# Attention scores from float16 pairs, two heads in an array pass, in an attention and feed-forward kernel

### Which function is being tuned?

```python
# x: (16, 512, 256) float32; E = 256, 16 heads of D = 16, latent width 128, hidden width 1024
def attn(x):
    q = (x @ wq).reshape(B, T, H, D)
    lat = x @ w_down
    k = (lat @ wk_up).reshape(B, T, H, D)
    v = (lat @ wv_up).reshape(B, T, H, D)
    q, k = _apply_rope(q, cos, sin), _apply_rope(k, cos, sin)
    scores = jnp.einsum('bqhd,bkhd->bhqk', q, k) * scale
    scores = jnp.where(allowed, scores, finfo.min)      # pages of 64: own page and those before
    out = jnp.einsum('bhqk,bkhd->bqhd', softmax(scores), v)
    return out.reshape(B, T, E) @ wo
def ffn(x):                                             # w1, w2, h1, h2, w3 are ternary
    h = silu(tlin(x, w1, s1)) * tlin(x, w2, s2)
    h = gelu(tlin(h, h1, sh1))
    h = gelu(tlin(h, h2, sh2))
    return tlin(h, w3, s3)
x = x + layernorm(attn(layernorm(x)))
x = x + layernorm(ffn(layernorm(x)))
```

### What was edited?

From batch 2 on, on the branch `fast`, q and k are split into a float16 part and what is left of it (with factors of 8 and 1/8), and three of their products are stacked in the rows: 48 rows of a head, four of the mask, and two of the negated maxima make 54 of 64 rows, so that an array pass holds two heads. Batches 0 and 1 keep the float32 stacks; their heads are taken in the order 0, 2, 1, 3 too. The forms go to the stacks through a DRAM tensor. The look at the weights takes three sums of squares more.

```diff
+HEAD_AT = (0, 2, 1, 3)
+ROWS16 = 3 * D
+ROW16_MAX = ROWS16 + TT
+            def spread16(b):
+                ...
+                for which, stack, order, done in ((0, k16, (0, 1, 0), k16_in), (1, q16, (0, 1, 2), q16_in)):
+                    tiles, count = ((k_forms, 2), (q_forms, 3))[which]
+                    for n in range(2):
+                        sp.wait_ge(left_made, 4 * (b - 2) + 2 * which + n + 1)
+                        sp.dma_start(forms_dram[which, 0:count, n].rearrange("f p t -> p f t"),
+                                     tiles[:, n, :, :]).then_inc(wrote16[which], 16)
+                    sp.wait_ge(wrote16[which], 32 * (b - 1))
+                    for j, form in enumerate(order):
+                        for side in range(2):
+                            at = side * P // 2 + j * D
+                            src = forms_dram[which, form].rearrange("n (d s g) t -> s (n d) g t", s=2, g=H // 2)
+                            sp.dma_start(stack[at:at + D, :, :], src[side]).then_inc(done, 16)
+            def make_near(b, n):                     # ScalarE, ahead of the first hidden layer's tiles
+                act.wait_ge(rotated, 4 * b + n + 1)
+                ...
+                nc.scalar.mul(near, rot16[:, n % 2, :], NEAR).then_inc(near_made, 1)
+                nc.scalar.mul(far, rot16[:, n % 2, :], 1.0 / NEAR).then_inc(near_made, 1)
+            def make_left(b, n):                     # VectorE
+                dve.wait_ge(near_made, 8 * (b - 2) + 2 * n + 2)
+                ...
+                nc.vector.scalar_tensor_tensor(out=left_, in0=rot16[:, n % 2, :], scalar=NEAR, in1=near, op0=ALU.mult,
+                                               op1=ALU.subtract).then_inc(left_made, 1)
+            def rotate16(b, n):                      # rotate() into two buffers instead of four
+                ...
+                if n >= 2:
+                    dve.wait_ge(near_made, 8 * (b - 2) + 2 * (n - 1))
+                if n >= 2 or not first16(b):
+                    dve.wait_ge(left_made, 4 * (b - 2) + n - 1)
+                ...
+            def split_max(b, half_):                 # three small VectorE operations, twice a batch
+                ...
@@ VectorE, head
                 if turns:
-                    rotate(p, 0)
-                    rotate(p, 1)
+                    turn(p, 0)
+                    turn(p, 1)
+                if split:
+                    make_left(p, 0)
+                    make_left(p, 1)
                 if a is not None:
                     attn_stats(a)
                 if turns:
-                    rotate(p, 2)
+                    turn(p, 2)
                 if a is not None:
                     add_attn(a)
+                if split:
+                    make_left(p, 2)
                 for m in range(CUT):
                     taken(f, fast, 1, m)
                     if turns and m == 0:
-                        rotate(p, 3)
+                        turn(p, 3)
+                    if split and m == 2:
+                        make_left(p, 3)
@@ TensorE, scores (max_scores likewise, with most=0)
+            def stacks(hh, g, split, most):
+                if split:
+                    rows, at = slice(hh // 2 * P // 2, hh // 2 * P // 2 + ROW16_MAX + 2 * most), NG * (hh % 2) + g
+                    return k16[rows, at, :], q16[rows, at, :]
+                rows = slice(hh * QUAD, hh * QUAD + ROW_MAX + most)
+                return k32[rows, g, :], q32[rows, g, :]
                 for h in range(2):
-                    quad = 2 * (u % 2) + h
-                    rows = slice(quad * QUAD, quad * QUAD + ROWS)
-                    last = nc.tensor.matmul(ps[:, bank + h, 0:n], k32[rows, g, k * P:(k + 1) * P], q32[rows, g, k * P:T],
+                    k_rows, q_rows = stacks(HEAD_AT[2 * (u % 2) + h], g, split, 1)
+                    last = nc.tensor.matmul(ps[:, bank + h, 0:n], k_rows[:, k * P:(k + 1) * P], q_rows[:, k * P:T],
                                             start=True, stop=True)
@@ TensorE, max_scores
+                if u == 0 and split:
+                    pe.wait_ge(rows16_in, 64)
+                    pe.wait_ge(k16_in, READS16 * (b - 1))
+                    pe.wait_ge(q16_in, READS16 * (b - 1))
@@ VectorE, check_scales
+                dve.wait_ge(proj_in, 64)
+                for n, w in enumerate((wq_sb[:].rearrange("p k n -> p (k n)"), wd_sb[:].rearrange("p k n -> p (k n)"),
+                                       wk_sb[:])):
+                    nc.vector.tensor_tensor(term[:, 0, 0:w.shape[1]], w, w, ALU.mult).then_inc(scales_seen, 1)
+                    ...
```

More of the change, by code:

```diff
@@ L41 @@
 ROW_MAX = ROW_MASK + TT
-ROWS = ROW_MAX + 1
 MOVES = 16 * D // 2
+HEAD_AT = (0, 2, 1, 3)
+ROWS16 = 3 * D
+ROW16_MAX = ROWS16 + TT
+UNIT = 1024.0
+NEAR = 8.0
+FAR = -60000.0
+READS16 = 16 * 6
+BOUNDS = (300.0, 3.1, 4.8)
 SLOT_BANKS = (2, 6, 0)
@@ L92, in program @@
         tmp = sb("tmp", [P, 2, T])
+        rot16 = turning[:, 0:2 * T].rearrange("p (n t) -> p n t", n=2)
+        forms = turning[:, 2 * T:15 * T // 2].bitcast(F16)
+        k_near, k_forms, q_forms = (forms[:, 0:T], forms[:, T:5 * T].rearrange("p (n f t) -> p n f t", n=2, f=2),
+                                    forms[:, 5 * T:11 * T].rearrange("p (n f t) -> p n f t", n=2, f=3))
+        q16, k16 = (both[:, :, :].rearrange("p g t -> p (g t)").bitcast(F16).rearrange("p (g t) -> p g t", t=T)
+                    for both in (q32, k32))
+        mt16 = mt[:, :].bitcast(F16)[:, 0:P]
+        consts16 = hid_b[:, 1, :].bitcast(F16).rearrange("p (c t) -> p c t", c=2)
         consts = hid_b[:, 0, :].bitcast(BF16).rearrange("p (c t) -> p c t", c=2)
@@ L131, in program @@
         mrow_in = [sem(f"mrow_in{n}") for n in range(2)]
+        mrow16_in = [sem(f"mrow16_in{n}") for n in range(2)]
+        wrote16 = [sem(f"wrote16_{n}") for n in range(2)]
+        near_made, left_made, k16_in, q16_in, rows16_made, rows16_out, rows16_in, max_split = (
+            sem(n) for n in ("near_made", "left_made", "k16_in", "q16_in", "rows16_made", "rows16_out", "rows16_in",
+                             "max_split"))
         x_in, xr_in, out_done = (sem(n) for n in ("x_in", "xr_in", "out_done"))
@@ L185, in max_bank, with halves, first16 @@
             return 4 + 2 * pair if f is not None or u % 2 == 0 else 2 * pair
+        def halves(b, fast):
+            return bool(fast) and not (isinstance(b, int) and b < 2)
+        def first16(b):
+            return isinstance(b, int) and b == 2
         def later(b):
@@ L236, in reload_x, with save_rows, set_rows16, max_rows16 @@
                 sp.dma_start(x1n[:], batch(x, b)).then_inc(xr_in, 16)
+            def save_rows():
+                sp.wait_ge(rows16_made, 2)
+                for c in range(2):
+                    sp.dma_start(rows_dram[c], consts16[ROW_MASK:QUAD, c, :]).then_inc(rows16_out, 16)
+            def set_rows16():
+                sp.wait_ge(rows16_out, 32)
+                for c, rows in enumerate((q16, k16)):
+                    for at in (ROWS16, P // 2 + ROWS16):
+                        sp.dma_start(rows[at:at + D, :, :],
+                                     rows_dram[c].unsqueeze(1).to_broadcast([D, H // 2, T])).then_inc(rows16_in, 16)
+            def spread16(b):
+                if first16(b):
+                    sp.wait_ge(av_done, STEPS * b)
+                    set_rows16()
+                for which, stack, order, done in ((0, k16, (0, 1, 0), k16_in), (1, q16, (0, 1, 2), q16_in)):
[10 more added lines that the diff above has]
+                            sp.dma_start(stack[at:at + D, :, :], src[side]).then_inc(done, 16)
+            def max_rows16(b, half_):
+                sp.wait_ge(mT_sb, 2 * b + half_ + 1)
+                for part in range(2):
+                    for i in range(2):
+                        rows = 2 * part * QUAD + half_ * QUAD + i * D
+                        groups = slice(NG * i + 2 * half_, NG * i + 2 * half_ + 2)
+                        sp.dma_start(q16[ROW16_MAX + part::P // 2, groups, :].rearrange("p g (t q) -> p (g t) q", q=P),
+                                     mt16[rows:rows + D, :]).then_inc(mrow16_in[half_], 16)
             def spread(b, f):
@@ L250, in max_rows @@
                 sp.wait_ge(mT_sb, 2 * b + half_ + 1)
-                sp.dma_start(q32[ROW_MAX::QUAD, 2 * half_:2 * half_ + 2, :].rearrange("p g (t q) -> p (g t) q", q=P),
-                             mt[half_ * QUAD:(half_ + 1) * QUAD, :]).then_inc(mrow_in[half_], 16)
+                for i in range(2):
+                    rows = half_ * QUAD + i * D
+                    sp.dma_start(q32[ROW_MAX + i * QUAD::2 * QUAD, 2 * half_:2 * half_ + 2, :].rearrange(
+                        "p g (t q) -> p (g t) q", q=P), mt[rows:rows + D, :]).then_inc(mrow_in[half_], 16)
             def store(b):
@@ L279, in head @@
                             load_chunk(c + SLOTS)
-                if p is not None:
```

(69 more changed lines are left out.)

104 lines of the change are left out of this document (76 added, 28 removed).

### What did one profiled run look like?

One profiled execution on the slowest core, in us unless ns is written; L12 is line 12 of the kernel. 1 busy time (PEld: TensorE's weight loads), 2 busy tenths in 40 slices (PEclk: granted clock), 3 DMA queues, 4 the chain that ended last, 5 costly groups with the idle time before them and its releaser, 6 DMA issues.

```text
span 2351.7 us, 36488 instructions
## 1 busy us (share of the span) xinstructions
PE 2245.4 (95%) x13600; PEld 1044.8 (44%) x13600; DVE 1466.3 (62%) x2901; ACT 1009.0 (43%) x1499; POOL 76.8 (3%) x80
## 2 busy tenths in 40 slices
PE   5959999999999999999999999999999999999988
PEld 2333544444454444444444444444444444444444
DVE  5563766657576675766667576666757666574543
ACT  3434435263543535344253534425353443535432
POOL 1000000000000000000000000000000000000000
PEclk8766999999999999999999999999999999999999
DMA  3220000000000000000000000000000000000000
GB/s 130 74 87 19 19 20 24 5 28 19 28 19 10 29 9 28 19 28 19 10 26 12 28 19 28 19 9 25 14 28 19 28 19 1 31 16 19 1 10 11
DMA packets 43342, 58.20 MB, mean 25 GB/s; under 512 B 4144, under 2 KB 32176, under 8 KB 43184
## 3 DMA queue, kind: packets, MB, share of 16 engines
q1 hardware_dynamic: 42544, 54.75, 6.9%
q10 hardware_dynamic: 640, 1.05, 0.1%
HBM read 30.10 MB, written 8.39 MB: 16 GB/s over the span
## 4 chain that ended last, share of the span: by engine, by line
PE 83%; issue 7%; DVE 6%; ACT 1%; ACTq 1%; DMA 1%; POOL 0%; DVEq 0%; POOLq 0%
PE ps L912 44%; PE ps L860 11%; PE ps L1002 8%; PE ps L871 8%; DVE mx L688 4%; PE ps L975 3%; PE ps L831 2%; PE ps L791 2%; PE ps L881 2%; PE ps L808 1%; PE ps L824 1%; PE ps L816 1%; ACTq L375 1%; ACT xnT L349 1%; DMA q<-rot 0%
## 5 line engine op out<-in xcount | busy, mean ns | idle before, releaser
L688 DVE TENSOR_REDUCE mx<-ps 128x2 f32<-128x256 f32 (+3 forms) x512 | 401.2, 821 | 161.1 <-PE ps L1002 152.4
L449 ACT ACTIVATE tmp<-ps,s_sb 128x512 f32<-128x512 f32 x256 | 175.9, 687 | 713.5 <-PE ps L912 709.1
L912 PE MATMUL ps<-hid_b,h_sb 128*128 128x512 f16 x2048 | 481.3, 380 | 0.0
L912 PE MATMUL ps<-hid_a,h_sb 128*128 128x512 f16 x2048 | 447.6, 379 | 1.7 <-DVE tmp L607 1.6
L396 ACT ACTIVATE hid_b<-ps 128x1024 f32<-128x1024 f32 (+3 forms) x512 | 327.9, 706 | 178.5 <-PE ps L860 173.3
L912 PEld LDWEIGHTS ps<-hid_b,h_sb 128*128 128x128 f16 x2048 | 181.8, 98 | 287.3 <-issue 64.0
L912 PEld LDWEIGHTS ps<-hid_a,h_sb 128*128 128x128 f16 x2048 | 199.8, 98 | 245.8 <-issue 10.8
L1002 PE MATMUL ps<-k,q 20*128 20x128 f32 (+3 forms) x2048 | 262.5, 516 | 27.9 <-DVE mx L688 17.1
L860 PE MATMUL ps<-q,k 21*128 21x512 f32 (+3 forms) x2048 | 280.9, 503 | 3.7 <-ACT hid_b L396 2.0
L912 PE MATMUL ps<-turned,w_sb 128*128 128x512 f16 x1024 | 236.2, 383 | 7.5 <-DVE tmp L607 7.5
L871 PE MATMUL ps<-hid_b,v_sb 128*17 128x512 f32 (+3 forms) x2048 | 198.9, 462 | 10.3 <-issue 7.3
(11 more groups left out here) (95 smaller groups left out, 1795.5 us busy)
## 6 DMA issues: line engine op xcount, KB each, us to landing
xt<-in_x SPq DMA_DIRECT2D x16, 512.0 KB, 3.8
k<-rot SPq DMA_DIRECT2D x256, 32.0 KB
hid_a<-in_h SPq DMA_DIRECT2D x16, 512.0 KB, 4.4
x1n<-in_x SPq DMA_DIRECT2D x16, 512.0 KB, 3.8
out<-tmp SPq DMA_DIRECT2D x16, 512.0 KB, 2.9
q<-rot SPq DMA_DIRECT2D x224, 32.0 KB
hid_a<-in_w SPq DMA_DIRECT2D x6, 512.0 KB, 5.1
q<-rot ACTq DMA_DIRECT2D x32, 32.0 KB
```

Of the source, the lines that this page charges most:

```text
L449: nc.scalar.activation(tmp[:, m % 2, :], ps[:, m % banks, :], ACT.Gelu, scale=s_sb[:, n, m:m + 1]).then_inc(done, 1)
L688: nc.vector.tensor_reduce(negmax[g // 2][:, 2 * pair:2 * pair + 2, g % 2, t], ps[:, max_bank(u, pair, f):max_bank(u, pair, f) + 2, 0:n], A ...
L912: last = nc.tensor.matmul(out_, lhs, rhs, start=(k == 0 and n == 0), stop=(k == src.shape[1] - 1 and n == len(pairs) - 1), skip_group_chec ...
```

### What were the times without the change?

| | before |
|---|---|
| median of 3 runs | 2347.16 us (2338.54 to 2352.58) |
| profiled execution | 2353.6 us, span 2351.7 us |
| TensorE busy | 2245.4 us, 95% |
| VectorE busy | 1466.3 us, 62% |
| ScalarE busy | 1009.0 us, 43% |
| chain that ended last | TensorE 83%, issue 7%, VectorE 6%, ScalarE 1% |
| the chain's largest lines | L912 44%, L860 11%, L1002 8%, L871 8%, L688 4% |
| mean granted clock of TensorE | 0.962 |

### Did it help?

Change in run time: -4.7%.

The kernel as changed takes 2234.67 us (median of 4 runs, 2226.16 to 2241.22) against 2344.95 us of before in 4 runs; the ratio is 0.9526, 95% interval 0.9482 to 0.9570. The profiled execution took 2241.22 us, its span 2239.4 us: 112.3 us less than the span of before.

The account below looks back on a forecast made before the run. TensorE was taken to bound every stage where the change acts. Gains of 4, 4 and 1.4 us, near 9 a batch, less a wait of 0 to 1, gave 14 x 8.3 - 3 = 113 us: 2235 us, between 2195 and 2295.

Parts of the forecast that it names:

- The main mechanism: Score and maxima products on TensorE: halving their time gains near 9 us a batch, after VectorE and ScalarE limit it.
- Halving: Both score products on TensorE: 16.4 and 17.6 us a batch are halved, removing 8.2 and 8.8 us.
- a rival: In the array: two float16 heads don't run at once, products cost as before, time near 2350 us; no separate chance.
- The maxima stretch: Row maxima: VectorE's reductions must free banks, so a quarter goes from 11.1 to 10.1 us, 4 us a batch gained.
- Attention: ScalarE's exponentials and hand-overs take over: about 6.2 us instead of 7.3 in three and a half quarters, 4 us gained.
- The last layer: Scores made ahead between the last layer's products: 1.4 us a batch gained.
- The way through DRAM: First hidden layer: last low part, write and reads fit 18 us after the last rotation; wait 0 to 1 us.
- The sum: Whole kernel: terms near 9 us a batch, entered as 14 x 8.3 - 3 = 113 us gained.
- the added bounds on weights: The look at the weights: costs about 3 us, once.
- The period of before: A batch in steady state before the change: about 143 us.

### Why was the prediction right, and which of its terms were not?

The prediction was 2235 us and the kernel took 2234.67 us. The main mechanism came out as forecast. That the number came this close is luck: three terms were off, and their errors cancelled.

**The main cause.** A batch's products for the scores and for the row maxima took 32.0 us of TensorE, the engine that sets the end, and took 15.4 us after the change. Of the 16.6 us, 5.6 us turned into waits of TensorE for VectorE and ScalarE, and 10.9 us reached the end of the stages. From this 1.96 us of waiting for the way through DRAM and about 0.8 us of a lower clock went off again.

**Halving.** The prediction put both kinds of products at half their TensorE time, 17.0 us a batch less, by a count of the heads that share the array and of the passes each needs. This step held: busy time on them fell by 235.0 us over 14 batches, 16.8 us each. A group of four heads of 512 columns went from 1.07 to 0.54 us in attention. The prediction also had a rival: if two float16 heads don't run at once, the products cost what they did and the time stays near 2350 us. Both parts are answered. With all heads put in one half of the array, so that no two run together, and nothing else changed, the kernel took 2286.8 us, so two at once are worth 52 us of the 110 us gained. But the rival's price was wrong, since the products then took 23.9 us a batch and not 32.0. Three things make up that difference in the traces. A float32 pair that stands alone takes 1.06 us, as long as four heads, where the float16 pair takes 0.53 us one head after the other and 0.32 us at once. Every float32 group takes about 0.1 us more besides. And in the maxima the second pair of a float32 group waits for its banks in some groups. The Trainium skill, "TensorEngine Tiling (Array Packing)", section "Key Properties", says that different tiles can work in parallel; the traces agree, with 0.54 us for four float16 heads in two halves and 0.97 us in one.

**The maxima stretch** (from the first product for the maxima to the first score product). This term was the one most off. Forecast was 4 us a batch, with 4.2 of 8.2 us of removed work lost to the wait for VectorE's reductions; the stretch gave 5.44 us (43.61 to 38.17), and TensorE's idle time in it grew by only 2.0 us. That the reductions hold it was right: with them over half of the columns the stretch fell to 35.49 us, TensorE waited for none in steady state, and the kernel took 2189.03 us. The Trainium skill, "TensorEngine Tiling (Array Packing)", section "PSUM Bottleneck", says that tiling does not speed up the emptying of PSUM, which may become the limit; the 2.68 us a batch agree. Where the gain came from: with each maxima product run twice, so that TensorE's array time is that of heads one after another, the stretch took 40.56 us, 2.39 us more. The other 3.05 us are what a float32 group took beyond that, the 0.1 us a group and the waits within groups; the traces show them (3.4 us in sum) and no run takes the two apart. Landing the first pair later in the doubled kernel cost 0.66 us.

**Attention** (from the first weighted sum to the first product of layer one). Forecast was 4 us a batch, held by ScalarE's exponentials and their hand-overs; 25.54 us became 21.60 us, 3.94 us. TensorE's idle time in it grew from 0.23 to 3.50 us, and with the score products run twice 2.4 of the 4.2 us of added work a batch went into waits, here and in the last layer. Both fit the hold, but no run made the exponentials shorter, so that ScalarE is what holds it is argued from the waits. In seven of 13 batches the stretch took about 23.1 us. In six of these VectorE's copy came late, TensorE idled 0.97 us, and the granted clock was 0.55 for the next 3.5 us, that is mostly at 1.2 in place of 2.4 GHz; a step of 1.05 us took 1.60 us. The prediction had no term for the clock. With a residual add moved off that copy's way an exponential held the same place, the undisturbed stretch stayed at 21.57 us, and the kernel took 2224.63 us, 10 us less and within the noise.

**The last layer.** Forecast 1.4 us, measured 1.48 us.

**The way through DRAM.** A wait of 0 to 1 us a batch was forecast; it was 1.96 us (the stretch of the first hidden layer, up to the first maxima product, went from 28.60 to 30.56 us). The step that failed is the time from which it was counted, the end of the last rotation: as the code has it, the last low part (what float16 leaves of q) came 5.9 us behind the rotation, after two more tiles. With it right behind the rotation the wait vanished and the kernel took 2200.82 us.

**The sum.** The terms of 4, 4 and 1.4 us add to 9.4, which the prediction called near 9 and entered, less the wait, as 8.3 us a batch. 3 us were put for the added bounds on weights; the whole start, up to the maxima of batch 2, became 1.4 us longer. The period of before was taken as 143 us and is 137.9 us; no term of the sum used it.

Per batch, 5.44 + 3.94 + 1.48 - 1.96 = 8.9 us, of which the falls of the clock took back about 0.8. The forecast was 8.3.

### What carries over to other kernels?

A float32 product for which only part of the array is filled gains more from float16 than its format says: ask of each how many of the array's parts are filled while it runs. When a longer preparation is set into a stage with slack, count its deadline from the last operation in program order that it needs, and put that operation first; here three moved lines were worth 34 us, beside the 110 us of the whole change. And test a claim of "at once" by taking the parallelism wholly away; an exchange of two heads, which left the overlap to the groups of four, moved the time by only 17 us, where taking it away wholly cost 52.

### What did the runs show that was not expected?

A float32 pair of heads (1.06 us) took as long as four heads (1.07 us in attention, 1.21 us in the maxima, where the second pair started 0.15 us late), while float16 took 0.32 us for a pair and 0.54 us for four.

A gap of 0.97 us on TensorE at the second quarter of attention was followed in six batches by a stretch of 3.5 us at a granted clock of 0.55, and in six others, with the same gap, by none: at 1256.94 us the step behind the gap took 1.05 us. What decides between them stays open. With the score products run twice the wait at that place was 0.49 us, and the clock fell in one of the 13 periods where it had fallen in eight. So that run cost 12 us where its stretches of undisturbed clock say 14 x 1.8 = 25 us.
